# One softmax over all edges in layer 1 of a four-layer graph network, in place of scans over groups of edges

## The chip, the cores and the metric

The kernel runs on one core of a Trainium2 chip. Its metric is the device time of one execution in microseconds (us); for the kernel before the median of three runs is 5487.14 us (5481.05 to 5491.3). The engines are called by the profile's names: PE (TensorE: matrix products), PEld (its weight loads), DVE (VectorE), ACT (ScalarE), POOL (GpSimd), SP (the queue that issues most plain transfers). PE's clock is granted at one of two levels, 1.2 GHz (shown as 0.50) and 2.4 GHz (1.00).

## The reference

Four graph layers over 50000 nodes with 64 features and 50000 edges, each followed by a residual sum and a layer norm. Layer 1, which the change rewrites, is graph attention:

```python
sent  = nodes[senders]
edges = sent @ We_k + We_b
s_att = edges @ Ws_k + Ws_b
r_att = nodes[receivers] @ Wr_k + Wr_b
x = mish(s_att + r_att)                      # x * tanh(softplus(x))
logits  = x @ Wa_k + Wa_b
seg_max = segment_max(logits, receivers)
unnorm  = exp(logits - seg_max[receivers])
weights = unnorm / segment_sum(unnorm, receivers)[receivers]
out = segment_sum(weights * edges, receivers)
```

`segment_*` combines all edges with one receiver. Layers 0 and 2 sum messages by receiver with no softmax; layer 3 has a softmax over the edges of one source. The edges come sorted by receiver (`dst`); the kernel sorts a copy by source (`src`) for layer 3.

## The kernel before

The program is a row of phases, each a block with a barrier of all engines behind it, so nothing of one phase overlaps the next. Edges lie in 392 tiles of 128 (padded), taken in 98 groups of 4 tiles (512 edges). The phases are: load, fill and prepare (weights, counts, layer 0's product); `order_phase` and `merge_phase` for receivers (tables of which edge belongs to which node tile); `sum_phase` (layer 0, and the sort by source); `norm_phase`; **`gat_phase`** (layer 1); norm; `rel_phase` (layer 2); norm; order and merge for sources; `att_phase`, **`run_softmax_phase`** and **`weighted_phase`** (layer 3); norm.

Sums by node are made in 98 windows of 8 steps by `reduce_parts`. For a window SP loads 8 tiles of messages from DRAM (`load`), DVE makes eight 128x128 one-hot matrices (`hots`, L831), PE multiplies the messages by them into PSUM (`steps`, L865), and DVE adds the result to the accumulator in SBUF (`add`, L841). Ahead of a window's products `steps` calls `rouse` (L794), products of a matrix of zeros with 512 columns that add nothing; the first clears the bank, the others are there for PE's clock. `begin` issues 16 of them; `AWAKE` is 16 and `STIR` is 2. Half the windows of layers 0 to 2 run inside the loop over groups, the other half behind it (`remaining`, with 3 zero products a window, and 17 in the first and every 24th). In `weighted_phase` all 98 windows stand behind each other, with one zero product each, and POOL multiplies the loaded messages by the edges' softmax weights first (`weigh`, L824).

`gat_phase` before takes each group through a long pipeline. Every engine runs its stages in a written-out order (`in_turn`: at step s a stage with lag l works on group s-l). POOL gathers the rows of senders and receivers with eight indirect DMAs (L1047); three buffers, so the gather of group g waits for the turn of group g-3. PE turns the rows (`turn`, L1064), ACT copies them out (L1113), PE makes the preactivation (`preact`, L1074), and for pairs of groups ACT and DVE make mish (L1119, L1154, L1123, L1160, L1127, L1164 to L1168). Then features lie on partitions and edges along the row, and the softmax is an online one: `spread` makes on PE a row that tells which edge continues its predecessor's receiver (`keep`, L1083) and the logits, repeated over 65 partitions (L1089, L1090); `tops` scans the running maximum on DVE (L1177); ACT takes two exponentials (L1137, L1139); `weigh` scans the running weighted sum (L1192); `turn_back` turns the state back through the edge weights on PE (L1099) and `finish` divides (L1199, L1201). Only the last edge of each receiver counts in the sums (`rel_last`, made in `merge_phase` beside `rel_every`). Each PE stage is followed by two zero products (`stir`).

`run_softmax_phase` turns a [128, 392] table of logits into a [98, 4x128] layout in which edges lie in their sorted order, finds maximum and sum of each run with few scans over whole rows, and leaves the weights in `n.alpha`; `n.first` and `n.last` mark where runs begin and end.

Of the kernel before, what the change touches and what calls it, by code (L numbers as in the profile page):

```python
# [8 lines left out]
ALU = mybir.AluOpType  # L9
ACT = mybir.ActivationFunctionType  # L10
# [5 lines left out]
P = 128  # L16
# [945 lines left out]
def gat_phase(nc, n, rows, name):  # L962

    A = D + 1
    GOT, FEAT = 3, 9
    ctx, sb, ps, sem = phase(nc, name)
    with ctx:
        reduce = reduce_parts(nc, n, n.rel_last, name, sb, ps, sem)
        got = sb("got", [P, GOT, G, P])
        feat = sb("feat", [P, FEAT, E], F32)  # L970
# [3 lines left out]
        keep_s = sb("keep_s", [A, E])  # L974
        top = sb("top", [A, 2, E + 1])
        decay = sb("decay", [A, 2, E])
        weight = sb("weight", [A, 2, E])
        state = sb("state", [A, 2, E])
        inv_den = sb("inv_den", [P, 2, G])
        outs = sb("outs", [P, 4, G, D])  # L980
        turned = [ps(f"turned{m}", [P, G, P]) for m in range(2)]
        z_p = ps("z_p", [P, E])
        keep = ps("keep", [A, G, P])
        score_p = ps("score_p", [A, E])
        back = ps("back", [P, G, A])
# [14 lines left out]
        keep_made = sem("keep_made")  # L1000
        keep_copied = sem("keep_copied")
        score_made = sem("score_made")
        start_set = sem("start_set")
        top_step = sem("top_step")
        drop_made = sem("drop_made")
        below_made = sem("below_made")
        weight_made = sem("weight_made")
        decay_made = sem("decay_made")
        weighted = sem("weighted")
        scanned = sem("scanned")  # L1010
        back_made = sem("back_made")
        inv_made = sem("inv_made")
        outs_made = sem("outs_made")

        flat = lambda a: a.rearrange("p c e -> p (c e)")
        pairs = lambda stage: lambda g: stage(g // 2) if g % 2 else None
        block = ctx.enter_context(nc.Block())

        @block.sync
        def _(sp):  # L1020
            first = sp.alloc_register(f"{name}_first_sp")
# [7 lines left out]
            def load_rows(w):  # L1029
                for g in (2 * w, 2 * w + 1):  # L1030
                    sp.wait_ge(msgs_out[g % 4], 16 * (g // 4 + 1))
                reduce.load(sp, first, w)

            in_turn([(store_rows, 12), (pairs(load_rows), 14)])
            reduce.remaining(sp=sp, reg=first)
# [19 lines left out]
        def _(pe):  # L1055
            regs = [pe.alloc_register(f"{name}_slot{i}") for i in range(2 * WIN)]
            reduce.begin(pe)

            def turn(g):
# [6 lines left out]
                reduce.stir(pe, STIR)  # L1066


            def preact(g):
                half = slice(g % 2 * D, g % 2 * D + D)  # L1070
                pe.wait_ge(feat_made, g + 1)
                if g >= 2:
                    pe.wait_ge(z_copied, g // 2)
                pe.matmul(z_p[half, :], lhsT=n.score_w[:], rhs=feat[:, g % FEAT], start=True, stop=True).then_inc(z_made, 1)  # L1074
                reduce.stir(pe, STIR)


            def spread(g):
                half = slice(g % 2 * D, g % 2 * D + D)
                if g >= 1:  # L1080
                    pe.wait_ge(keep_copied, g)
                for c in range(G):
                    mm = pe.matmul(keep[:, c, :], lhsT=n.marks_dst[:, g, 1, c:c + 1].broadcast_to([P, A]), rhs=n.ident_b[:],  # L1083
                                   start=True, stop=True)
                mm.then_inc(keep_made, 1)
                pe.wait_ge(mish_made, g // 2 + 1)
                if g >= 1:
                    pe.wait_ge(below_made, g)
                pe.matmul(score_p[:], lhsT=n.wa[half, :], rhs=t[half, g // 2 % 2], start=True, stop=False)  # L1089
# [1223 lines left out]
```

## Time and profile before

| | us |
|---|---|
| median of three runs | 5487.14 (5481.05 to 5491.3) |
| the profiled execution's own time | 5512.13 |
| its span | 5510.4 |
| PE / PEld busy | 4180.5 (76%) / 3010.9 (55%) |
| DVE busy | 3403.6 (62%) |
| POOL busy | 2835.6 (51%) |
| ACT busy | 1145.2 (21%) |
| mean granted clock of PE | 0.763 |

Busy shares are means over the whole span; since phases don't overlap, each phase has its own limit and is read by itself.

### The profile page before, as it was taken

The page shows a single profiled execution, that of the slowest core. Times are in us where ns is not written, and L with a number is a line of the kernel's source. Part 1 is how long each engine was busy: PE and PEld are TensorE (multiplying, and loading weights), DVE is VectorE, ACT ScalarE, POOL GpSimd, SP SyncE. Part 2 cuts the span into 40 slices and gives each one's busy share as a digit, 9 for nine tenths or more (in the row PEclk, how much of TensorE's full clock was granted, in tenths as well). Part 3 has the DMA queues.
Part 4 walks back from the last instruction along what each step waited for, and adds up shares of the span by engine and source line. Part 5 has one row for each costly group of instructions (what it writes and reads, how often), then busy time and mean ns, then how long its engine had stood idle before and what let it go on. Part 6 is the DMA issues. An engine that isn't in the chain of part 4 may idle for free. (4 is left out here: it accounts for less than half of the span.)

```text
span 5510.4 us, 78172 instructions
## 1 busy us (share of the span) xinstructions
PE 4180.5 (76%) x24413; PEld 3010.9 (55%) x24413; DVE 3403.6 (62%) x7823; ACT 1145.2 (21%) x2547; POOL 2835.6 (51%) x2551
## 2 busy tenths in 40 slices
PE   6785666666678277777777787699985599997994
PEld 5674555555557023333333356588874366665994
DVE  8774555555555466777767756798876455123445
ACT  7683111111110322222222201211102011110002
POOL 0000777777760676666666400777722456561223
PEclk9898777777779567777777769899998666685555
DMA  4231111111113211111111113322224233341225
GB/s 112 62 94 55 38 37 37 39 36 37 37 43 83 106 33 41 40 39 39 41 41 39 33 44 94 110 70 70 69 77 139 77 91 93 91 102 43 71 71 122
DMA packets 364113, 357.90 MB, mean 65 GB/s; under 512 B 168432, under 2 KB 256034, under 8 KB 363738
## 3 DMA queue, kind: packets, MB, share of 16 engines
q1 hardware_dynamic: 225914, 236.54, 14.9%
q0 software_dynamic: 75264, 65.18, 6.3%
q10 hardware_dynamic: 62560, 51.34, 2.8%
q8 instruction: 215, 3.52, 0.3%
q14 instruction: 160, 1.31, 0.1%
HBM read 234.85 MB, written 130.78 MB: 66 GB/s over the span
## 5 line engine op out<-in xcount | busy, mean ns | idle before, releaser
L1047 POOL DMA_INDIRECT edges_got<-x,cols_dst x784 | 876.4, 1118 | 392.8 <-issue 226.3
L794 PE MATMUL edges_sums<-zero_b 128*128 128x512 bf16 x1658 | 556.3, 441 | 179.7 <-PEq L62 132.6
L865 PEld LDWEIGHTS edges_sums<-edges_win,edges_step_hot 128*128 128x128 f32 x4704 | 586.3, 196 | 45.1 <-issue 8.0
L865 PE MATMUL edges_sums<-edges_win,edges_step_hot 128*128 x4704 | 572.2, 276 | 5.5 <-DVE edges_step_hot L831 3.0
L1432 POOL DMA_INDIRECT edges_got<-x,cols_src x392 | 406.1, 1036 | 274.7 <-PE edges_turned L1457 140.8
L2200 POOL TENSOR_TENSOR acc<-acc,norm_inv 128x896 f32<-128x896 f32 x76 | 153.5, 2033 | 712.9 <-DVE norm_inv L2149 537.5
L1267 POOL DMA_INDIRECT edges_got<-x,cols_dst x392 | 444.9, 1135 | 123.7 <-issue 119.3
L735 POOL DMA_INDIRECT sorted_src<-edges_moved,edges_place x392 | 441.6, 1126 | 123.5 <-issue 122.4
L935 POOL DMA_INDIRECT edges_got<-y,cols_dst x392 | 399.8, 1020 | 166.0 <-issue 166.0
L642 DVE CUSTOM_DVE_ANT_0 edges_picked<-edges_found,edges_lo_hot 128x256 bf16<-128x256 f32 x392 | 165.0, 421 | 436.7 <-DMA sorted_src<-edges_moved,edges_place 430.2
L794 PEld LDWEIGHTS edges_sums<-zero_b 128*128 128x128 bf16 x1658 | 154.4, 112 | 504.2 <-issue 447.9
L1295 PE MATMUL edges_msg<-rel_w,edges_parted_t 128*128 128x256 f32 x1568 | 361.1, 384 | 6.7 <-DVE edges_picked L1345 0.6
L1099 PE MATMUL edges_back<-edge_w,edges_state 65*128 65x65 f32 x784 | 145.0, 345 | 290.8 <-DVE edges_outs L1201 290.3
L865 PEld LDWEIGHTS sums_sums<-sums_win,sums_step_hot 128*128 128x128 f32 x1568 | 353.4, 331 | 9.0 <-issue 0.3
L689 PE MATMUL edges_found<-edges_free_hi,edges_hi_turned 98*128 98x256 bf16 x784 | 307.0, 397 | 62.5 <-DVE edges_free_lo L633 61.8
L865 PE MATMUL sums_sums<-sums_win,sums_step_hot 128*128 x1568 | 341.4, 412 | 0.0
L841 DVE TENSOR_TENSOR acc<-acc,edges_sums 128x512 f32 x294 | 201.0, 684 | 218.3 <-PE edges_sums L865 209.2
L1295 PEld LDWEIGHTS edges_msg<-rel_w,edges_parted_t 128*128 128x128 f32 x1568 | 291.7, 191 | 53.5 <-issue 17.1
L1540 DVE TENSOR_SCALAR edges_hot<-edges_kinds,part 100x512 bf16<-100x512 bf16 x196 | 69.1, 393 | 406.3 <-PE edges_msg L1472 402.2
L1099 PEld LDWEIGHTS edges_back<-edge_w,edges_state 65*128 65x128 f32 x784 | 135.5, 258 | 332.9 <-issue 332.3
L689 PE MATMUL edges_found<-edges_free_lo,edges_hi_turned 98*128 98x256 bf16 x784 | 312.4, 403 | 0.0
L680 PE MATMUL edges_keys<-ident_b,hi 128*128 128x128 bf16 x392 | 73.1, 265 | 306.1 <-DVE edges_place L652 306.1
(391 smaller groups left out, 8531.7 us busy)
## 6 DMA issues: line engine op xcount, KB each, us to landing
edges_win<-msgs SPq DMA_DIRECT2D x294, 256.0 KB
x<-acc ACTq DMA_DIRECT2D x84, 448.0 KB
msgs<-edges_outs SPq DMA_DIRECT2D x294, 128.0 KB, 1.7
edges_keys<-step_keys SPq DMA_DIRECT2D x98, 256.0 KB
sums_win<-msgs SPq DMA_DIRECT2D x98, 256.0 KB
edges_got<-x,cols_dst POOLq DMA_INDIRECT x1176
prepare_xin<-xpad SPq DMA_DIRECT2D x98, 128.0 KB, 2.2
y<-prepare_yw SPq DMA_DIRECT2D x98, 128.0 KB, 1.7
```

The costliest lines, as they stand in the source:

```text
L642: nc.vector.tensor_tensor_reduce(picked[:, c], found[s % slots][:, c], lo_hot[:, s, c], 1.0, 0.0, ALU.mult, ALU.add, base[:, s, c:c + 1])
L689: mm = pe.matmul(found[s % slots][:, c, :], lhsT=hi_turned[:, s, 2 * c + h, :], rhs=part[:, s, h, :], start=(h == 0 and part is free_hi), ...
L735: pool.indirect_dma_start(out=table, out_offset=bass.IndirectOffsetOnAxis(ap=place[:, s, c:c + 1], axis=0), in_=moved[:, s, c, :], in_offs ...
L794: pe.matmul(bank, lhsT=n.zero_b[:], rhs=n.zero_b[:, 0:1].broadcast_to([P, WIN * D]), start=True, stop=False, skip_group_check=True)
L841: nc.vector.tensor_tensor(to, to, sums[w % 2][:], ALU.add).then_inc(added, 1)
L865: mm = pe.matmul(rows_of(sums[w % 2])[:, bass.ds(at[WIN + i], D)], lhsT=hot[:, w % 2, i, :], rhs=rows_of(win[:, w % SLOTS])[:, bass.ds(at[ ...
L935: pool.indirect_dma_start(out=got[:, m, c, :], out_offset=None, in_=rows, in_offset=bass.IndirectOffsetOnAxis(ap=n.cols_dst[:, g, 0, c:c + ...
L1047: pool.indirect_dma_start(out=got[:, m, c, end * D:(end + 1) * D], out_offset=None, in_=rows, in_offset=bass.IndirectOffsetOnAxis(ap=n.col ...
L1099: mm = pe.matmul(back[:, c, :], lhsT=state[:, g % 2, c * P:(c + 1) * P], rhs=n.edge_w[:], start=True, stop=True)
L1267: pool.indirect_dma_start(out=got[:, m, c, :], out_offset=None, in_=rows, in_offset=bass.IndirectOffsetOnAxis(ap=n.cols_dst[:, g, 0, c:c + ...
L1295: mm = pe.matmul(msg[g % 2][:, c].rearrange("p l d -> p (l d)"), lhsT=parted_t[:, g % 2, half, c * P:(c + 1) * P], rhs=n.rel_w[:, half].re ...
L1432: pool.indirect_dma_start(out=got[:, g % GOT, c, :], out_offset=None, in_=rows, in_offset=bass.IndirectOffsetOnAxis(ap=n.cols_src[:, g, c: ...
```

## The change

1. `gat_phase` keeps gather, turn, preact and mish. The scans, the `keep` rows, the turn back, the window sums and all zero products leave it. New are `sent` (PE: the edge features, four products a group), `add_own` (DVE: adds the bias and makes the message), `score` (PE: one logit per edge, four products with one column a group) and `copy_score` (ACT, to `n.score`). `z_p` gets two banks, `feat` keeps two buffers of nine.
2. Behind it run `run_softmax_phase` and `weighted_phase` for layer 1 too, with all 98 windows.
3. `weighted_phase`, now used by layers 1 and 3, issues 4 zero products in a window, and 17 in windows 0, 24, 48, 72 and 96.
4. `order_phase` and `merge_phase` for receivers no longer make `last_key`, the mark rows and `rel_last`; they make `n.first` and `n.last`. A few small tables of weights change shape.

```diff
 def gat_phase(nc, n, rows, name):
-        reduce = reduce_parts(nc, n, n.rel_last, name, sb, ps, sem)
...
-            in_turn([(store_rows, 12), (pairs(load_rows), 14)])
-            reduce.remaining(sp=sp, reg=first)
+            in_turn([(store_rows, 4)])
...
+            def sent(g):
                 if g >= 2:
+                    pe.wait_ge(outs_made, g - 1)
                 for c in range(G):
+                    mm = pe.matmul(sent_p[g % 2][:, c, :], lhsT=feat[0:D, g % 2, c * P:(c + 1) * P], rhs=n.edge_w[:],
                                    start=True, stop=True)
+                mm.then_inc(sent_made, 1)
+            def score(g):
                 pe.wait_ge(mish_made, g // 2 + 1)
...
+                    mm = pe.matmul(score_p[g % 2][:, c:c + 1], lhsT=t[half(g), g // 2 % 2, c * P:(c + 1) * P],
+                                   rhs=n.wa[half(g), :], start=True, stop=True)
+                mm.then_inc(score_made, 1)
+            in_turn([(turn, 1), (preact, 2), (sent, 2), (score, 7)])
...
-            in_turn([(copies, 1), (copy_keep, 7), (pairs(add_bias), 2), (pairs(exp_z), 3), (pairs(denominator), 4), (exps, 8)])
+            in_turn([(copies, 1), (pairs(add_bias), 2), (pairs(exp_z), 3), (pairs(denominator), 4), (copy_score, 7)])
...
+            in_turn([(add_own, 3), (pairs(clamp), 3), (pairs(double), 4), (pairs(activate), 5)])
@@ weighted_phase
-            in_turn([(lambda w: reduce.steps(pe, regs, w), 0)], WINDOWS)
+            in_turn([(lambda w: reduce.steps(pe, regs, w, AWAKE if w % 24 == 0 else STIR + 1), 0)], WINDOWS)
@@ merge_phase
-                for to, (_, keys) in zip(rel_p, tables):
-                    for q in range(4):
-                        pe.matmul(to[:, h, 0:HALF], lhsT=keys[:, q, :], rhs=at[:, q, part], start=(q == 0), stop=False)
-                        pe.matmul(to[:, h, 0:HALF], lhsT=wide[:], rhs=past[:, q, part], start=False, stop=(q == 3))
+                for q in range(4):
+                    pe.matmul(rel_p[:, h, 0:HALF], lhsT=n.every_key[:, q, :], rhs=at[:, q, part], start=(q == 0), stop=False)
+                    pe.matmul(rel_p[:, h, 0:HALF], lhsT=wide[:], rhs=past[:, q, part], start=False, stop=(q == 3))
@@ build
         gat_phase(nc, n, n.x1, "edges1")
+        run_softmax_phase(nc, n, None, "runs1")
+        weighted_phase(nc, n, "sums1")
```

PE's order in the loop of `gat_phase` before, one step of it (a step without a window's sums; `edges_turned` is `turn`, `edges_z_p` `preact`, `edges_back` `turn_back`, `edges_keep` and `edges_score_p` `spread`):

```order
L1064 MATMUL edges_turned<-ident,edges_got 128x128 x4
L794 MATMUL edges_sums<-zero_b 128x512 x2
L1074 MATMUL edges_z_p<-edges_feat,score_w 64x512
L794 MATMUL edges_sums<-zero_b 128x512 x2
L1099 MATMUL edges_back<-edge_w,edges_state 128x65 x4
L794 MATMUL edges_sums<-zero_b 128x512 x2
L1083 MATMUL edges_keep<-ident_b,marks_dst 65x128 x4
L1089 MATMUL edges_score_p<-edges_t,wa 65x512
L1090 MATMUL edges_score_p<-ones,wa_b 65x512
L794 MATMUL edges_sums<-zero_b 128x512 x2
```

The same place now, and the last steps of the loop with the start of the softmax phase behind it:

```order
L1037 MATMUL edges_turned<-ident,edges_got 128x128 x4
L1045 MATMUL edges_z_p<-edges_feat,score_w 64x512
L1053 MATMUL edges_sent_p<-edge_w,edges_feat 128x64 x4
L1063 MATMUL edges_score_p<-wa,edges_t 128x1 x4
L1045 MATMUL edges_z_p<-edges_feat,score_w 64x512
L1053 MATMUL edges_sent_p<-edge_w,edges_feat 128x64 x4
L1063 MATMUL edges_score_p<-wa,edges_t 128x1 x24
L966 UNCONDITIONAL_BRANCH
L1533 UNCONDITIONAL_BRANCH
L1543 MATMUL runs_turned<-ident,score 98x128 x4
```

A step has four kinds of products left and no zero products; behind the last gathered group stand the `score` products of seven groups.

DVE's order in the same loop now, for one pair of groups (L1108 is `clamp`, L1114 `double`, L1118 to L1122 `activate`, L1128 `add_own`):

```order
L1128 TENSOR_TENSOR edges_outs<-edges_sent_p,edge_b 128x256
L1114 SCALAR_TENSOR_TENSOR edges_t<-edges_u 128x512
L1128 TENSOR_TENSOR edges_outs<-edges_sent_p,edge_b 128x256
L1108 TENSOR_SCALAR edges_u<-edges_z 128x512
L1118 RECIPROCAL edges_u<-edges_u 128x512
L1119 TENSOR_TENSOR edges_t<-edges_t,edges_z 128x512
L1122 TENSOR_TENSOR edges_t<-edges_t,edges_u 128x512
```

Before, the same pair also had two maximum scans, two state scans, eight other row operations, two divisions, and a window's one-hots and add.

## Rows read from the trace of the kernel before

**Rows 1.** Stretches: us, busy (and instructions) by engine, then PEclk, DMA share, GB/s.

```profile
1858.00:3130.00 1272.00, 948.05 (x3482) 425.69 (x3482) 839.30 (x1105) 280.70 (x501) 876.37 (x784) 0.75 0.16 38
...
3300.00:3400.00 100.00, 88.93 (x657) 73.92 (x657) 61.47 (x68) 0.00 (x0) 0.00 (x0) 1.00 0.32 89
...
5100.00:5200.00 100.00, 100.00 (x457) 97.58 (x456) 49.57 (x54) 0.00 (x0) 27.86 (x27) 0.50 0.26 72
```

**Rows 2.** Groups by line: gathers of layers 1 and 2 (busy, mean ns | idle).

```profile
L1047 POOL DMA_INDIRECT edges_got<-x,cols_dst x784 | 876.4, 1118 | 392.8 <-issue 226.3 <-PE edges_turned L1064 162.4 <-POOLq L62 4.1
...
L1267 POOL DMA_INDIRECT edges_got<-x,cols_dst x392 | 444.9, 1135 | 123.7 <-issue 119.3 <-POOLq L62 4.4
```

**Rows 3.** Timeline of POOL, start of layer 1 (start, us, line, [idle before]).

```profile
1859.14 1.08 POOL L1047 DMA_INDIRECT edges_got<-x,cols_dst  x1 [4.12 <-POOLq L62]
...
1906.05 1.21 POOL L1047 DMA_INDIRECT edges_got<-x,cols_dst  x1 [0.30 <-issue]
...
1919.28 1.00 POOL L1047 DMA_INDIRECT edges_got<-x,cols_dst  x1 [0.30 <-issue]
...
1921.88 1.43 POOL L1047 DMA_INDIRECT edges_got<-x,cols_dst  x1 [0.30 <-issue]
...
1947.24 1.62 POOL L1047 DMA_INDIRECT edges_got<-x,cols_dst  x1 [0.30 <-issue]
```

**Rows 4.** Timeline of DVE in the same stretch.

```profile
1905.70 0.69 DVE L1160 SCALAR_TENSOR_TENSOR edges_t<-edges_u 128x512 f32<-128x512 f32 x1 [8.83 <-ACT edges_u L1123]
...
1917.82 3.35 DVE L1164 RECIPROCAL edges_u<-edges_u 128x512 f32<-128x512 f32 x1
...
1921.76 0.69 DVE L1168 TENSOR_TENSOR edges_t<-edges_t,edges_u 128x512 f32<-128x512 f32 x1
```

**Rows 5.** Timeline of PE and PEld at the low clock, layers 1 and 3.

```profile
1871.15 1.12 PE L1064 MATMUL edges_turned<-ident,edges_got 128*128 128x128 f32 x4 [7.05 <-DMA edges_got<-x,cols_dst]
...
1883.30 1.97 PE L1074 MATMUL edges_z_p<-edges_feat,score_w 128*64 128x512 f32 x2
...
5009.48 0.50 PEld L1469 LDWEIGHTS edges_msg<-node_w,edges_feat 64*128 64x128 f32 x2
```

**Rows 6.** Timeline of PE, first windows of layer 3's weighted sums.

```profile
5071.12 5.51 PE L794 MATMUL sums_sums<-zero_b 128*128 128x512 bf16 x17 [1.90 <-PEq L62]
...
5078.35 0.39 PE L794 MATMUL sums_sums<-zero_b 128*128 128x512 bf16 x1
...
5084.96 0.64 PE L794 MATMUL sums_sums<-zero_b 128*128 128x512 bf16 x1
...
5088.70 0.63 PE L794 MATMUL sums_sums<-zero_b 128*128 128x512 bf16 x1
```

**Rows 7.** Timeline of PE, layer 1's windows behind its loop.

```profile
3347.59 3.87 PE L794 MATMUL edges_sums<-zero_b 128*128 128x512 bf16 x17 [0.34 <-issue]
...
3353.03 0.81 PE L794 MATMUL edges_sums<-zero_b 128*128 128x512 bf16 x3
...
3355.41 0.81 PE L794 MATMUL edges_sums<-zero_b 128*128 128x512 bf16 x3
...
3358.33 0.82 PE L794 MATMUL edges_sums<-zero_b 128*128 128x512 bf16 x3 [0.37 <-issue]
```

**Rows 8.** Timeline of DVE: last operations of layer 1, `att_phase` and layer 3's sums.

```profile
3424.97 0.69 DVE L841 TENSOR_TENSOR acc<-acc,edges_sums 128x512 f32 x1 [5.20 <-PE edges_sums L865]
...
5019.80 0.57 DVE L1565 SCALAR_TENSOR_TENSOR score<-score 128x392 f32<-128x392 f32 x1
...
5439.98 0.69 DVE L841 TENSOR_TENSOR acc<-acc,sums_sums 128x512 f32 x1 [3.04 <-PE sums_sums L865]
```

**Rows 9.** Timeline of DVE and PE in order and merge for receivers.

```profile
499.43 1.06 DVE L1771 TENSOR_TENSOR order_dst_fields<-order_dst_edges 98x512 f32<-98x512 int32 x1
...
524.32 0.52 PEld L1876 LDWEIGHTS merge_dst_rel_p<-merge_dst_at,last_key_dst 98*128 98x128 f32 x2
...
530.01 2.79 PE L1879 MATMUL merge_dst_row_p<-merge_dst_past,ones 98*1 98x392 f32 x8
```

More of the change, by code:

```diff
@@ L973, in gat_phase @@
         t = sb("t", [P, 2, E])
[L974 to L979, printed above, removed]
         outs = sb("outs", [P, 4, G, D])
         turned = [ps(f"turned{m}", [P, G, P]) for m in range(2)]
[L982 to L985, printed above, removed]
+        z_p = [ps(f"z_p{m}", [P, E]) for m in range(2)]
+        sent_p = [ps(f"sent_p{m}", [P, G, D]) for m in range(2)]
+        score_p = [ps(f"score_p{m}", [P, G]) for m in range(2)]
         gathered = [sem(f"gathered{m}") for m in range(GOT)]
@@ L1027, in store_rows @@
                              rows_of(outs[:, g % 4])).then_inc(msgs_out[g % 4], 16)
[L1029 to L1032, printed above, removed]
-            in_turn([(store_rows, 12), (pairs(load_rows), 14)])
-            reduce.remaining(sp=sp, reg=first)
+            in_turn([(store_rows, 4)])
+            for m in range(4):
+                sp.wait_ge(msgs_out[m], 16 * len(range(m, NG, 4)))
         @block.gpsimd
@@ L1092, in spread @@
-                reduce.stir(pe, STIR)
-            def turn_back(g):
-                pe.wait_ge(scanned, g + 1)
-                if g >= 1:
-                    pe.wait_ge(outs_made, g)
-                for c in range(G):
-                    mm = pe.matmul(back[:, c, :], lhsT=state[:, g % 2, c * P:(c + 1) * P], rhs=n.edge_w[:], start=True, stop=True)
-                mm.then_inc(back_made, 1)
-                reduce.stir(pe, STIR)
-            in_turn([(turn, 1), (preact, 2), (turn_back, 10), (spread, 7), (pairs(lambda w: reduce.steps(pe, regs, w, AWAKE if w % 8 == 0 else 0)), 16)])
@@ L1730, in order_parts @@
     other, kind = (SRC, T16) if by_dst else (DST, T200)
-    fields = 5 if by_dst else 1
+    fields = 3 if by_dst else 1
     edges = [sb(f"edges{m}", [QA, 4, P, 4], I32) for m in range(3)]
-    f = sb("fields", [QA, 5, 4, P])
+    f = sb("fields", [QA, 3, 4, P])
+    same = sb("same", [QA, 4, P])
     parts_i = sb("parts_i", [QA, 2, 4, P], I32)
@@ L1831, in merge_phase @@
     KEYS = STEPS // 7
-    tables = [(n.rel_every, n.every_key)] + ([(n.rel_last, n.last_key)] if by_dst else [])
     ctx, sb, ps, sem = phase(nc, name)
@@ L1847, in merge_phase @@
         of_node = sb("of_node", [1, WINDOWS, WIN])
-        rel_p = [ps(f"rel_p{m}", [P, 2, 512]) for m in range(2)]
+        rel_p = ps("rel_p", [P, 2, 512])
         row_p = ps("row_p", [1, 2, 512])
@@ L2240, in build @@
         n.cols_src = sb("cols_src", [P, NG, G], I32)
-        n.marks_dst = sb("marks_dst", [P, NG, 3, G], BF16)
+        n.kinds_dst = sb("kinds_dst", [P, NG, G], BF16)
+        n.first = sb("first", [QA, 4, P])
+        n.last = sb("last", [QA, 4, P])
+        n.score = sb("score", [P, ROOM])
+        n.alpha = sb("alpha", [P, ROOM])
         n.falls = sb("falls", [1, 1], I32)
@@ L2279, in build @@
         norm_phase(nc, n, n.x3, None, PAD, "norm2")
-        with ExitStack() as runs:
-            n.first = runs.enter_context(nc.sbuf_tensor("first", [QA, 4, P], F32))
-            n.last = runs.enter_context(nc.sbuf_tensor("last", [QA, 4, P], F32))
-            order_and_merge(nc, n, SRC, "src")
-            n.score = runs.enter_context(nc.sbuf_tensor("score", [P, ROOM], F32))
-            n.alpha = runs.enter_context(nc.sbuf_tensor("alpha", [P, ROOM], F32))
-            att_phase(nc, n, n.x3, "edges3")
-            run_softmax_phase(nc, n, 1e-12, "runs3")
-            weighted_phase(nc, n, "sums3")
+        order_and_merge(nc, n, SRC, "src")
+        att_phase(nc, n, n.x3, "edges3")
+        run_softmax_phase(nc, n, 1e-12, "runs3")
+        weighted_phase(nc, n, "sums3")
         norm_phase(nc, n, out, None, N_NODES, "norm3")
```

172 lines of the change are left out of this document (50 added, 122 removed).

## The prediction

> **What bounds the kernel now.** I first cut the span into its phases with the table of stretches, since the phases don't overlap and a share of the whole span says little. Two phases matter. Layer 1's loop over groups lasts from 1858 to 3130, and in it PE is busy for 948 us, POOL for 876 and DVE for 839 of 1272, at a mean clock of 0.75: nothing is full, three engines wait for each other in turn [rows 1]. The table of groups says what POOL, the engine that feeds the loop, waits for: its 784 gathers take 876.4 us, 226.3 us are the gaps between two issues, and 162.4 us are waits for PE to have turned an older group [rows 2]. So the loop is 162 us longer than POOL needs, because the pipeline of scans behind it is slower. Behind the loop stand 49 windows of sums to the last add at 3424.97 [rows 8].
>
> The second phase is layer 3's weighted sums, 98 windows from 5071.12 to the add that ends at 5440.67 (5439.98 + 0.69), 369.6 us [rows 6, 8]. There PE is busy 100% at a granted clock of 0.50, while the same window products in layer 1's tail run at 1.00 with PE 89% busy [rows 1]. The difference to be seen in the two timelines is the zero products: one a window in layer 3, three in the tail. In layer 3 the clock does rise during the 17 zeros at the start (the next window begins after 7.23 us, and its zero product takes 0.39), and three windows later a window takes 3.73 (5084.96 to 5088.70) [rows 6]. In the tail a window with three zeros takes 2.92 (3355.41 to 3358.33), or 2.38 (3353.03 to 3355.41) right behind a window of 17 zeros, which took 5.44 [rows 7]. PE's idle time of 0.37 in the 2.92 is "issue": the sequencer, which also loads 16 registers a window, is late, and has caught up behind 17 zeros. So 2.38 is PE's own time and 2.92 the sequencer's.
>
> **Tables for receivers.** DVE loses four row operations ahead of the transposes in `order_phase`, the first of 1.06 us [rows 9]; the four that it gains stand behind the point that PE waits for, beside transposes and ACT's copies, so I count 4 us as gained (0 to 4). In `merge_phase` the 16 pairs of `rel_last` products last from 524.32 to 530.01, 5.7 us, in each of two halves [rows 9], and they stand on the chain to DVE: 11 us. With two DVE operations less, 16 us in all.
>
> **Layer 1's loop.** POOL's gathers are unchanged. Undisturbed, one starts every 1.30 us (1.00 and a gap of 0.30), so 784 take 1019 us. DVE stretches some of them: 1.21 where L1160 runs beside it, 1.43 and 1.62 where the products that end with L1168 do; the 3.35 us of the reciprocal L1164 leave the gather at 1919.28 at 1.00 [rows 3, 4]. Per pair of groups that is 0.2 plus 0.4 to 0.6, so 0.64 to 0.83 us, from the operations that stay. In the whole loop, with all operations, the mean is 1118 ns [rows 2], 0.12 above 1.00, or 1.9 us a pair. I take 1.0 us a pair, near the lower bound since most of the operations leave: 49 us, loop 1068 us. Bounds: 1056 (0.75 a pair), and 1137 at the pace of layer 2's gathers, (444.9 + 123.7) / 392 = 1.45 us [rows 2].
>
> A rule of the Trainium skill speaks against this: "SBUF — State Buffer", section "SBUF: two separate sides", says that a GpSimd-issued DMA, whose descriptors software writes, is locked out for the whole of a VectorE operation that holds their shared port. The rows bear out part of that: gathers are stretched by 0.2 to 0.6 us, less than the operations last, and not at all by the reciprocal. Stretched by their whole length, four row operations a pair of at most 0.69 us [rows 4] would add up to 2.8 us a pair, 137 us, a loop of 1156; that is rival (a).
>
> Does POOL really run free? It waits for the turn three groups back, and PE's step has now no zero products, so it will mostly be at the low clock. At it a turn takes 1.12 and a preactivation 1.97; `sent` and `score` are eight passes each, bound by weight loads of 0.25 (0.50 for two) [rows 5], so 2 each: 7.1 us a group against 10.7 of gathers. DVE has about 7 us a pair (3.35, four of at most 0.69, two `add_own`), ACT less. So the waits of 162 us go, and nothing is late in their place; that is what covers the new `sent`, `add_own`, `score` and `copy_score`. Without that cover the loop would go at PE's pace.
>
> Behind the last gather there is no cover: landing (1.8 us: the eighth gather ends at 1869.3, its turn begins at 1871.15 [rows 3, 5]), then the turn, two steps of preact, sent and score with mish behind them, and, since ACT takes its stages in written order, exponential and denominator each a step late, the reciprocal of 3.35, two products, and two groups of scores. I add 25.5 us (17 if nothing queues, 28 at most). So the loop lasts 1068 + 1.8 + 25.5 = 1095.
>
> **Softmax over all edges.** From the last operation of `att_phase` (5019.80 + 0.57) to the first zero product of the sums is 50.8 us [rows 6, 8], barriers included; layer 1 pays the same.
>
> **Weighted sums, twice.** 17 zeros take 5.44 and 3 take 2.38 with PE never idle, so a zero product costs 0.22 at the high clock [rows 7], and I estimate 0.44 at the low one. A window of four: 2.38 + 0.22 = 2.60 if PE binds, 2.92 + 0.22 = 3.14 if the sequencer does and pays in full; I take 2.95, the sequencer's time and a little, since the added product fills idle time. The first window begins with 16 more zeros: 7.23 + 3.5 = 10.7. Then 93 windows at 2.95 (274) and four of 17 zeros at 5.44 (22): 307 us, with the loads, POOL's weighting (27.86 us for 27 windows) and DVE's work (61.47 us of 100 in the tail) beside it [rows 1]. Layer 3 gains 369.6 - 307 = 63.
>
> **The sum.** Layer 1 from its first gather, 1859.14 [rows 3], to the end of its last add, 3425.66 [rows 8], is 1566.5 us. It becomes 1095 + 51 + 307 = 1453, a gain of 113. With 63 and 16: 192 us. The profiled execution's own time is 5512.1, so 5320; the median of the runs is 0.45% below the profiled one (5487.1), and scaled likewise it is **5296 us**.
>
> **Rivals.** (a) The gathers go at layer 2's pace, or DVE's operations stretch them by their whole length: 1137 to 1156 for 1068, so 5365 to 5385. For it: layer 2 gathers the same rows with DVE beside it, at 1.45. Against: the gathers of 1.00 to 1.62 stand in this very loop, beside operations that stay.
> (b) PE keeps the loop at its old pace. The loop's gathers lasted 1265 (876.4 + 226.3 + 162.4 [rows 2]); 197 us more than forecast give 5492, no change. For it: the 162 us were waits for PE, and PE loses its zeros and so its clock. Against: 7.1 of 10.7 us, and the first groups, when PE does little else, at an unbroken 1.30.
> (c) Slower: four zeros a window do not hold the clock in the weighted sums, where POOL's step stands in the loop. Then they only cost: 3.73 + 3 x 0.44 = 5.05 a window instead of 2.95. Over 186 windows that is 391 us and the time some 5685. It decides from 92 slow windows on (192 / 2.1), one of the two phases and no more. For it: layer 3's clock fell within three windows of the start. Against: three zeros hold it at 1.00 through the tail [rows 1], and every 24th window has 17.
> (d) The change does nothing for layer 1: 98 windows and a phase of 51 us stand where 49 windows stood. The sum has this in it, 1453 against 1566; with the pace of (a) layer 1 still gains 44.
>
> **Chances and range.** Forecast 0.75; (a) 0.10; (b) 0.05; (c) in both phases 0.07, in one of them 0.03 (about 5490). So faster 0.87, no change 0.05, slower 0.08, where 0.2% (11 us) is about what a measurement of this kernel tells from no change. The unknown costs, taken to their bounds: gathers -12 to +69, windows of both phases -65 to +35, tail -8 to +3. They will not all stand at one end; 5240 to 5375 holds the forecast and the nearer end of (a).
>
> **What would show it.** POOL with no wait for PE and a mean gather of about 1.06 us; the loop's last gather about 1068 us after its first; PEclk 0.5 to 0.7 in the loop and 1.00 in both sums; window starts 2.9 to 3.0 apart; both sums about 307 us. Wrong would be a POOL row with waits on `turn`, gathers of 1.1 or more, or PEclk 0.50 in the sums with 5 us a window.

## The result and the profile after

The changed kernel takes 5265.38 us (median of four runs, 5233.57 to 5280.17); the kernel before took 5487.45 beside it (5481.05 to 5491.3). The ratio is 0.9588, 95% interval 0.9546 to 0.963: 4.1% faster. The forecast was 5296 with a range of 5240 to 5375.

The profiled executions differ by more, 5512.13 to 5233.57, since the one of before was its slowest and the one of after its fastest. Phase by phase (first instruction of a phase to the first of the next, from the timelines):

| us | forecast | before | after | gain |
|---|---|---|---|---|
| tables for receivers | -16 | 63.2 | 47.3 | 15.8 |
| layer 1, first gather to last add | 1453 | 1566.5 | 1407.5 | 159 |
| attention phase of layer 3 (code unchanged) | 0 | 686 | 652 | 34 |
| layer 3's weighted sums | 307 | 370 | 302 | 68 |
| everything | 5320 | 5512.1 | 5233.6 | 278.5 |

Layer 1's loop in the changed kernel, in the table of stretches (us, busy and instructions of PE, PEld, DVE, ACT, POOL; PEclk, DMA share, GB/s), and POOL's group of gathers (busy, mean ns | idle, what ended it):

```profile
2100.00:2500.00 400.00, 220.91 (x836) 143.99 (x836) 121.36 (x134) 66.89 (x133) 307.38 (x305) 0.54 0.15 38
```

```profile
L1023 POOL DMA_INDIRECT edges_got<-x,cols_dst x784 | 793.4, 1012 | 242.6 <-issue 238.5 <-POOLq L62 4.1
```

The line answers to that of L1047 [rows 2]: the 162.4 us of waits for PE are gone, and the mean gather fell from 1118 to 1012 ns. POOL now waits for nothing but its own issue; PE runs at half clock (0.54) and is idle nearly half of the time. What it waits for stands in its timeline of one pair (start, us, line, tile [idle before, what ended it]):

```profile
2304.43 1.12 PE L1037 MATMUL edges_turned<-ident,edges_got 128*128 128x128 f32 x4 [5.43 <-DMA edges_got<-x,cols_dst]
...
2314.93 1.11 PE L1037 MATMUL edges_turned<-ident,edges_got 128*128 128x128 f32 x4 [4.77 <-DMA edges_got<-x,cols_dst]
2315.97 1.97 PE L1045 MATMUL edges_z_p<-edges_feat,score_w 128*64 128x512 f32 x2
2317.87 1.97 PE L1053 MATMUL edges_sent_p<-edge_w,edges_feat 64*128 64x64 f32 x8
2319.64 1.81 PE L1063 MATMUL edges_score_p<-wa,edges_t 64*128 64x1 f32 x8
```

A group's step takes 6.5 us at the low clock (2314.93 to 2321.45; the forecast counted 7.1), a group's gathers 10.5, and each step begins with a wait of about 5 us for landed rows. That is the picture of a loop that its gathers set.

The end of the loop, in the timelines of POOL, DVE and ACT:

```profile
2870.17 1.00 POOL L1023 DMA_INDIRECT edges_got<-x,cols_dst  x1 [0.30 <-issue]
...
2887.28 3.35 DVE L1118 RECIPROCAL edges_u<-edges_u 128x512 f32<-128x512 f32 x1 [0.79 <-ACT edges_u L1090]
...
2894.74 0.26 ACT L1094 ACTIVATE score<-edges_score_p,wa_b 128x4 f32<-128x4 f32 x1 [0.62 <-PE edges_score_p L1063]
```

From 1839.20 (first gather) to 2871.17 the gathers take 1032 us, and the tail behind them 23.8. Both weighted sums in the table of stretches; these lines answer to layer 3's at 0.50 [rows 1]:

```profile
2944.00:3247.00 303.00, 282.47 (x2006) 228.66 (x2041) 222.51 (x196) 0.00 (x0) 110.87 (x98) 0.99 0.31 86
...
4861.00:5162.00 301.00, 281.54 (x2006) 228.29 (x2039) 221.67 (x196) 0.00 (x0) 113.90 (x98) 1.00 0.31 87
```

Windows with four zeros in PE's timeline, layer 1 (where it says x3, one of the four records is missing): 2.6 us behind the 33 zeros of the start, later 2.65 to 3.12, the longer ones with idle time that ends in "issue":

```profile
2955.46 1.03 PE L794 MATMUL sums_sums<-zero_b 128*128 128x512 bf16 x3
...
2958.06 1.03 PE L794 MATMUL sums_sums<-zero_b 128*128 128x512 bf16 x4
...
2992.58 1.04 PE L794 MATMUL sums_sums<-zero_b 128*128 128x512 bf16 x4
...
2995.58 1.04 PE L794 MATMUL sums_sums<-zero_b 128*128 128x512 bf16 x4 [0.23 <-issue]
...
2998.70 0.81 PE L794 MATMUL sums_sums<-zero_b 128*128 128x512 bf16 x3 [0.35 <-issue]
```

### The profile page after: what moved, and what is told of

The parts are those of the page before. It is cut to its first block and busy times, and to the rows that moved or that the text cites. A ratio compares the mean times of both kernels' runs of the same rounds, so it can differ in the third digit from the quotient of the medians.

```text
span 5231.9 us, 76334 instructions
## 1 busy us (share of the span) xinstructions
PE 3706.3 (71%) x23857; PEld 2882.3 (55%) x24143; DVE 2989.8 (57%) x7089; ACT 1017.1 (19%) x2350; POOL 2879.3 (55%) x2649
## 5 line engine op out<-in xcount | busy, mean ns | idle before, releaser
L1023 POOL DMA_INDIRECT edges_got<-x,cols_dst x784 | 793.4, 1012 | 242.6 <-issue 238.5
L1193 POOL DMA_INDIRECT edges_got<-x,cols_dst x392 | 450.5, 1149 | 123.4 <-issue 119.3
L824 POOL TENSOR_TENSOR sums_win<-sums_win,alpha 128x512 f32<-128x512 f32 x196 | 224.8, 1147 | 515.4 <-DMA sums_win<-msgs 515.2
L1037 PE MATMUL edges_turned<-ident,edges_got 128*128 128x128 f32 x392 | 109.3, 434 | 548.0 <-DMA edges_got<-x,cols_dst 548.0
L1128 DVE TENSOR_TENSOR edges_outs<-edges_sent_p,edge_b 128x256 f32<-128x256 f32 x98 | 41.6, 424 | 720.4 <-PE edges_sent_p L1053 720.4
L865 PEld LDWEIGHTS edges_sums<-edges_win,edges_step_hot 128*128 128x128 f32 x3136 | 386.7, 194 | 29.6 <-issue 6.3
L865 PE MATMUL edges_sums<-edges_win,edges_step_hot 128*128 x3136 | 375.3, 273 | 12.6 <-issue 2.9
L1037 PEld LDWEIGHTS edges_turned<-ident,edges_got 128*128 128x128 f32 x392 | 70.1, 217 | 557.1 <-DMA edges_got<-x,cols_dst 557.1
L865 PE MATMUL sums_sums<-sums_win,sums_step_hot 128*128 x3136 | 370.8, 271 | 0.0
L831 DVE TENSOR_TENSOR sums_step_hot<-iota_p,rel_every 128x1024 f32<-128x1024 f32 x196 | 325.7, 1663 | 2.0 <-PEq L62 2.0
L2080 ACT ACTIVATE norm_sq<-acc 128x896 f32<-128x896 f32 x112 | 105.8, 948 | 1015.8 <-DVE norm_eps L2044 991.0
```

What stands on the lines that cost most here:

```text
L824: nc.gpsimd.tensor_tensor(rows, rows, n.alpha[:, bass.ds(e, WIN)].unsqueeze(2).broadcast_to([P, WIN, D]), ALU.mult).then_inc(weighed, 1)
L831: nc.vector.tensor_tensor(hot[:, w % 2], n.iota_p[:].unsqueeze(1).broadcast_to([P, WIN, P]), rel, ALU.is_equal).then_inc(step_hots_made, 1)
L865: mm = pe.matmul(rows_of(sums[w % 2])[:, bass.ds(at[WIN + i], D)], lhsT=hot[:, w % 2, i, :], rhs=rows_of(win[:, w % SLOTS])[:, bass.ds(at[ ...
L1023: pool.indirect_dma_start(out=got[:, m, c, end * D:(end + 1) * D], out_offset=None, in_=rows, in_offset=bass.IndirectOffsetOnAxis(ap=n.col ...
L1037: mm = pe.transpose(turned[g % 2][:, c, :], got[:, g % GOT, c, :], n.ident[:])
L1193: pool.indirect_dma_start(out=got[:, m, c, :], out_offset=None, in_=rows, in_offset=bass.IndirectOffsetOnAxis(ap=n.cols_dst[:, g, 0, c:c + ...
```

## The experiments

**Theory.** POOL's gathers set layer 1's loop, PE's clock is hidden there, and DVE stretches single gathers a little; zero products hold PE's clock in the weighted sums, and that is all that layer 3's sums gained. **Rivals:** the zeros only fill idle time; PE still sets the loop; DVE locks gathers out for its operations' whole length. The 34 us of the attention phase had no theory before; the one formed on seeing them is that its clock wanders whatever the change. Phases of the profiled runs, and medians of four runs each, with the ratio to the kernel before on the same chip:

| kernel | loop | sums, layer 1 | attention | sums, layer 3 | median | ratio, interval |
|---|---|---|---|---|---|---|
| changed kernel | 1057 | 303 | 652 | 302 | 5265.38 | 0.9588, 0.9546 to 0.963 |
| one zero in both sums | 1059 | 369 | 688 | 366 | 5381.5 | 0.9787, 0.9748 to 0.9826 |
| before + zeros alone | 1565 with sums | - | 655 | 303 | 5432.04 | 0.9898, 0.9852 to 0.9945 |
| two zeros | 1057 | 302 | 655 | 302 | 5252.53 | 0.957, 0.9529 to 0.9611 |
| one zero, rare bursts | 1059 | 369 | 691 | 370 | 5390.0 | 0.9813, 0.9788 to 0.9839 |
| zeros in the loop | 1072 | 303 | 674 | 303 | 5272.03 | 0.9617, 0.9597 to 0.9637 |
| more products | 1072 | 303 | 688 | 303 | 5278.03 | 0.9621, 0.9603 to 0.9638 |
| thin rows | 1042 | 302 | 672 | 303 | 5249.21 | 0.9561, 0.9529 to 0.9594 |
| half the gathers | 573 | 303 | 670 | 303 | 4771.79 | 0.8709, 0.869 to 0.8727 |
| attention, ten zeros | 1057 | 303 | 604 | 303 | 5191.49 | 0.945, 0.9414 to 0.9486 |
| attention, eight zeros | 1061 | 303 | 604 | 304 | 5185.35 | 0.9461, 0.9445 to 0.9477 |
| attention, one zero | 1057 | 303 | 629 | 305 | 5210.72 | 0.9497, 0.9474 to 0.952 |

### Zeros in the weighted sums

One zero a window again:

```diff
-            in_turn([(lambda w: reduce.steps(pe, regs, w, AWAKE if w % 24 == 0 else STIR + 1), 0)], WINDOWS)
+            in_turn([(lambda w: reduce.steps(pe, regs, w), 0)], WINDOWS)
```

> The changed kernel, with one zero product a window again in both weighted sums. Theory (the zeros hold TensorE's clock, and that alone is what layer 3's sums gained): both sums run at a granted clock of 0.50 and last about 370 us each, what layer 3's took before, instead of 303 and 302; so +135 us, about 5400. Rival (zeros only fill idle time, and the gain has another source, such as the order of DVE's or POOL's work): both sums stay at 302 to 310 us and the time at 5265. Layer 1's loop stays at 1057 us by either.

The stretch behind layer 1's first windows, and layer 3's phase:

```profile
3050.00:3319.00 269.00, 263.71 (x1201) 262.32 (x1224) 130.77 (x143) 0.00 (x0) 72.90 (x70) 0.50 0.25 68
...
4964.00:5329.00 365.00, 353.15 (x1649) 347.19 (x1682) 181.26 (x196) 0.00 (x0) 102.66 (x98) 0.53 0.26 71
```

Both sums are back at the old pace and clock; they take 130 us more, as the theory had it. The rival, idle time only, is out. By the ratios the whole costs 0.0199 x 5487 = 109 us; the rest of the 135 lies within the intervals.

The kernel before with the opposite edit (the + line above taken out, the - line put in), so zeros in layer 3's sums and nothing else:

> The kernel before, with only the zero products of the change in layer 3's weighted sums. Theory: that phase goes from 370 to 302 us, nothing else moves, 5487 - 68 = 5419. Rival: the phase gains only together with the rest of the change; then it stays at 370 and the time at 5487. The attention phase of layer 3, whose code the change leaves alone, lasted 686 us in the kernel before and 652 in the changed one: if that gain belongs to the changed layer 1, it stays near 686 here; if it is a wandering of the clock, it may lie anywhere between, or beyond.

Layer 3's sums in the table of stretches:

```profile
5033.00:5334.00 301.00, 281.36 (x2006) 228.13 (x2038) 221.27 (x195) 0.00 (x0) 108.92 (x98) 1.00 0.31 87
```

The phase falls from 370 to 303, with nothing else of the change present: the zeros alone make that gain. The ratio gives 56 us (30 to 81 by its interval). And the attention phase, in a program whose layer 1 is that of before, lasts 655.

Two zeros (`STIR - 1` for `STIR + 1`):

> The changed kernel, with two zero products a window in both weighted sums instead of four (every 24th window still has 17). If the clock holds at 1.00 and PE's sequencer, which loads 16 registers a window, sets the pace: windows stay 2.9 us apart, both sums at about 302, no change from 5265. If the clock holds and PE's own time sets the pace: 2 x 0.22 us a window less, 40 us a phase, 5185. If two zeros do not hold the clock: windows of 3.73 + 0.44 = 4.2 us, some 115 us more a phase, about 5500. I expect the first, with doubt whether two are enough.

Layer 3's sums in the table of stretches:

```profile
4862.00:5163.00 301.00, 242.37 (x1820) 210.17 (x1855) 222.22 (x196) 0.00 (x0) 113.59 (x98) 0.99 0.31 87
```

PE has 39 us less to do than with four (242.37 against 281.54), and the phase is as long. The timeline shows what ends the windows:

```profile
5002.39 0.38 PE L794 MATMUL sums_sums<-zero_b 128*128 128x512 bf16 x1 [0.82 <-DVE acc L841]
...
5005.07 0.60 PE L794 MATMUL sums_sums<-zero_b 128*128 128x512 bf16 x2 [0.57 <-issue]
...
5008.03 0.60 PE L794 MATMUL sums_sums<-zero_b 128*128 128x512 bf16 x2 [0.63 <-issue]
```

Windows are 2.7 to 3.0 apart. The idle time of the whole phase ahead of the zeros, in the table of groups (busy, mean ns | idle, what ended it):

```profile
L794 PE MATMUL sums_sums<-zero_b 128*128 128x512 bf16 x252 | 73.3, 390 | 59.3 <-issue 47.9 <-DVE acc L841 6.1 <-POOL sums_win L824 3.1
```

Most of it ends in "issue", little in DVE or POOL. So PE's own products are not the pace; that the sequencer is, as the forecast read it, rests on these rows. Zeros up to that pace are free.

One zero, but 17 in every 24th window (`0` for `STIR + 1`):

> The changed kernel, with 17 zero products in every 24th window of both weighted sums and one in the others, where it has four in the others. Two in the others held the clock at 1.00; one in all, without the 17, left it at 0.50 after the first windows. Theory (it is the zeros of each window that hold the clock, and a burst lasts three windows or so): both sums lie near the 366 to 369 us of one zero throughout, less some 5 to 15 us for the windows behind each burst: 350 to 365, time 5265 + 105 to 125, some 5380. Rival (a burst every 24 windows is enough): 302, 5265.

Two stretches of layer 1's sums:

```profile
3050.00:3150.00 100.00, 92.88 (x475) 87.91 (x485) 53.09 (x57) 0.00 (x0) 32.80 (x29) 0.62 0.26 74
3150.00:3315.00 165.00, 159.51 (x763) 151.89 (x778) 79.50 (x86) 0.00 (x0) 45.08 (x42) 0.56 0.24 66
```

369 and 370 us: the bursts lift the clock here and there (0.62, 0.56 for 0.50) and gain nothing in time; even my 5 to 15 us were too much. It is the steady zeros that hold it.

### Layer 1's loop

Zero products on PE, ahead of the transposes and of `sent`:

```diff
+                rouse(pe, n, flat(turned[g % 2][:]), 2 * STIR)
                 pe.wait_ge(gathered[g % GOT], 128 * (g // GOT + 1))
...
+                for _ in range(4 * STIR):
+                    pe.matmul(flat(sent_p[g % 2][:]), lhsT=n.zero_b[:], rhs=n.zero_b[:, 0:1].broadcast_to([P, G * D]), start=True,
+                              stop=False, skip_group_check=True)
```

> The changed kernel, with zero products put back into layer 1's loop: four of 512 columns ahead of each group's transposes and eight of 256 ahead of the sent rows, 1.8 us a group at the high clock and 3.5 at the low one. Theory (POOL's gathers set the loop, 10.5 us a group, and PE's clock is hidden): PEclk in the loop rises from 0.53, or if it does not, PE takes up to 7.1 + 3.5 = 10.6 us a group; the loop stays at 1057 us (1050 to 1070) and the time at 5265. Rival (PE still sets the pace, as in the kernel before): the loop moves by more than 30 us, down if the clock rises (every PE step is then shorter), up towards 1200 if it does not.

POOL's gathers and a stretch of the loop:

```profile
L1023 POOL DMA_INDIRECT edges_got<-x,cols_dst x784 | 804.5, 1026 | 242.8 <-issue 238.7 <-POOLq L62 4.1
```

```profile
2100.00:2500.00 400.00, 276.20 (x1271) 151.85 (x1272) 117.17 (x129) 66.67 (x132) 308.69 (x300) 0.72 0.17 37
```

The clock rises to 0.72 and the loop does not get shorter; POOL again never waits for PE. It gets 15 us longer, 2 more than I allowed: 11 in the gathers (mean 1026 for 1012 ns) and 3 in the tail. The 11 are clear of noise: in the seven kernels with the changed kernel's loop the gathers last 1031 to 1033 us, first to last. The 3 are not, since the tails of these kernels differ by as much (23.6 to 26.6). DVE has the same operations as before this edit. The timelines of POOL and DVE show where such time comes from:

```profile
2311.43 1.47 POOL L1023 DMA_INDIRECT edges_got<-x,cols_dst  x1 [0.30 <-issue]
...
2317.12 1.00 POOL L1023 DMA_INDIRECT edges_got<-x,cols_dst  x1 [0.30 <-issue]
2318.43 1.49 POOL L1023 DMA_INDIRECT edges_got<-x,cols_dst  x1 [0.30 <-issue]
```

```profile
2308.14 3.35 DVE L1122 RECIPROCAL edges_u<-edges_u 128x512 f32<-128x512 f32 x1
2311.41 0.63 DVE L1123 TENSOR_TENSOR edges_t<-edges_t,edges_z 128x512 f32<-128x512 f32 x1
...
2318.35 0.69 DVE L1118 SCALAR_TENSOR_TENSOR edges_t<-edges_u 128x512 f32<-128x512 f32 x1
```

Each long gather starts just behind a DVE row operation (2311.43 behind 2311.41, 2318.43 behind 2318.35) and is about 0.48 longer, a little less than what was left of that operation (0.61 in both cases). In the changed kernel the same products start 0.10 us behind a gather's start, and that gather takes 1.00 (POOL, then DVE):

```profile
2302.03 1.00 POOL L1023 DMA_INDIRECT edges_got<-x,cols_dst  x1 [0.30 <-issue]
```

```profile
2302.13 0.63 DVE L1119 TENSOR_TENSOR edges_t<-edges_t,edges_z 128x512 f32<-128x512 f32 x1
2302.79 0.69 DVE L1122 TENSOR_TENSOR edges_t<-edges_t,edges_u 128x512 f32<-128x512 f32 x1
```

So what counts in this loop is whether an operation is running as a gather begins. Counted over all 784 gathers in the same timelines: in the changed kernel 78 begin while a clamp, a doubling or a product runs, and these carry 12.1 us above 0.998 each; the other 706 carry none, among them 103 that begin beside a reciprocal and 28 beside `add_own`. With PE's zeros 87 gathers begin so, with 19.8 us, and four more, which begin up to 0.05 us ahead of the product behind the reciprocal, carry 2.1. So 9.8 of the 11 us lie in gathers that meet such an operation. That PE's zeros shifted DVE's operations there is argued.

Where the line runs is not settled. In the kernel before, the gather of 1.62 at 1947.24 [rows 3] begins 0.13 us ahead of a product, and is longer by the product's whole length (DVE):

```profile
1947.37 0.62 DVE L1165 TENSOR_TENSOR edges_t<-edges_t,edges_z 128x512 f32<-128x512 f32 x1
```

Four more products a pair on DVE:

```diff
+                for i in range(4):
+                    dve.wait_ge(idle_made, 4 * w + i + 1)
+                    nc.vector.tensor_tensor(idle[:, 2], idle[:, 0], idle[:, 1], ALU.mult).then_inc(idle_made, 1)
```

> The changed kernel, with four more products of 128x512 on DVE (0.69 us each, on tiles of their own, used by nothing) behind each pair's last product. They take 2.8 us of DVE time a pair, which has 21 us. Theory (a row operation of DVE stretches the gather beside it by a part of a microsecond, and how much depends on where in the gather it falls): a pair loses 0.3 us at the rate measured in the changed kernel (0.28 a pair with its own operations) to 0.8 at the rate of my forecast (0.2 an operation), so the loop goes from 1057 to 1072 to 1096. Rival (a DVE operation locks the gather out for its whole length): 2.8 us a pair, 1190. Rival (DVE does not matter to the gathers): 1057.

POOL's gathers in the table of groups:

```profile
L1025 POOL DMA_INDIRECT edges_got<-x,cols_dst x784 | 802.4, 1023 | 242.8 <-issue 238.7 <-POOLq L62 4.1
```

196 more operations cost the gathers 9 us (802.4 against 793.4), 0.05 us each; the loop is 15 us longer, the tail with the last pair's four products among it. 137 us was the price by whole lengths: that rival is out, and my own 0.2 an operation is too high as well. How four products in a row meet the gathers (DVE, then POOL):

```profile
2312.88 2.86 DVE L1128 TENSOR_TENSOR edges_idle<-edges_idle 128x512 f32<-128x512 f32 x4
```

```profile
2313.40 1.04 POOL L1025 DMA_INDIRECT edges_got<-x,cols_dst  x1 [0.30 <-issue]
2314.75 1.14 POOL L1025 DMA_INDIRECT edges_got<-x,cols_dst  x1 [0.31 <-issue]
```

Two gathers begin beside them, with some 0.17 and 0.27 us left of one product, and lose 0.04 and 0.14. So it is in the changed kernel too: 52 of the 78 gathers are stretched, each by the rest of the operation less 0.13 us; for the others the rest is too short or the operation begins with the gather. The Trainium skill, "SBUF — State Buffer", section "A bandwidth-pool intuition that's wrong (but worth ruling out)", has it that a GpSimd-issued transfer beside a VectorE copy is blocked until the operation's end and some 115 ns. The rows agree that the gather waits for the operation that runs, so the price is a rest and not the whole length that rival (a) took; the 115 ns on top do not show.

The rest of one operation is not always all. In the kernel before, where DVE's operations follow each other more closely, L1160 starts before L1181 has ended, and a gather that begins beside L1181 waits for both (POOL, then DVE):

```profile
2199.62 1.67 POOL L1047 DMA_INDIRECT edges_got<-x,cols_dst  x1 [0.30 <-issue]
```

```profile
2199.13 0.69 DVE L1181 TENSOR_TENSOR edges_decay<-edges_decay,edges_top 65x512 f32<-65x512 f32 x1
2199.74 0.68 DVE L1160 SCALAR_TENSOR_TENSOR edges_t<-edges_u 128x512 f32<-128x512 f32 x1
```

0.20 us are left of L1181, and the gather loses 0.67: the time to the end of L1160, 0.80, less 0.13.

DVE's five row operations of a pair on 4 columns for 512:

```diff
-                nc.vector.reciprocal(u[:, w % 2], u[:, w % 2]).then_inc(inv_den_made, 1)
+                nc.vector.reciprocal(u[:, w % 2, 0:4], u[:, w % 2, 0:4]).then_inc(inv_den_made, 1)
```

and likewise the clamp, `double` and the two products.

> The changed kernel, with DVE's five row operations of each pair in layer 1's loop (clamp, double, reciprocal, two products) on 4 of the 512 columns; the logits of the other columns are left out of this, PE, ACT and the gathers do what they did. Theory (what stands above 1.30 us a gather in the loop is DVE's row operations beside some of them): the gathers' mean goes from 1012 ns to 1000 and the first to the last from 1032 us to 1019 to 1025; the reciprocal's 3.3 us leave the tail as well, so the loop goes from 1057 to 1040 to 1050. Rival (the 12 ns above 1.00 have another source, such as the stores or the add on DVE that reads PSUM): the gathers' mean stays at 1010 to 1014 ns, and the loop shortens by the tail's 4 us only.

The same row of this kernel:

```profile
L1023 POOL DMA_INDIRECT edges_got<-x,cols_dst x784 | 782.7, 998 | 242.6 <-issue 238.5 <-POOLq L62 4.1
```

The floor: 782.7 us of gathers, mean 998 ns. What DVE's row operations cost the changed kernel's gathers is 793.4 - 782.7 = 10.7 us, 0.22 a pair, where the forecast had 1.0. The loop is 15 us shorter, the other 4 in the tail.

Half the gathers from the fourth group on:

```diff
-                for end in range(2):
+                for end in range(2 if g < GOT else 1):
...
-                pe.wait_ge(gathered[g % GOT], 128 * (g // GOT + 1))
+                pe.wait_ge(gathered[g % GOT], 128 + 64 * (g // GOT))
```

> The changed kernel, with layer 1's loop gathering only the receivers' rows of each group, four gathers instead of eight, from the fourth group on; the senders' half of the tile keeps old rows, so the layer's values are left out of this. It shows what stands next behind the gathers. Theory: POOL needs 4 x 1.3 = 5.2 us a group, PE at the low clock 7.1 (my count: turn 1.12, preactivation 1.97, sent and score 2 each); PE becomes the bound, the loop lasts 98 x 7.1 + 27 = 723 us, and the time is 4930. If PE's pace is 10 us or more a group, the cover that my forecast rested on was thin: the loop stays above 1000. If PE is quicker than 5.2 us a group: 540.

The same row, and a stretch of the loop:

```profile
L1023 POOL DMA_INDIRECT edges_got<-x,cols_dst x404 | 420.0, 1040 | 127.0 <-issue 120.4 <-POOLq L62 4.1 <-PE edges_turned L1037 2.4
```

```profile
1900.00:2300.00 400.00, 369.25 (x1633) 244.05 (x1632) 234.58 (x259) 131.33 (x261) 309.45 (x298) 0.65 0.21 49
```

573 us where I expected 723, not far from the 540 of a PE that is quicker than the gathers. POOL waits for PE 2.4 us in all. PE, 92% busy, keeps up with 5.4 us a group (543 us from the first gather to the last, less 24 gathers at 1.30, over 95 groups). At the low clock its step took 6.5; here the clock is 0.65. So the cover over `sent` and `score` was thicker than my 7.1 of 10.7, and is nearly used up at half the gathers.

### The attention phase of layer 3

Ten zeros a group:

```diff
-                stir(1)
+                stir(2)
...
-                stir(STIR)
+                stir(STIR + 2)
...
-                rouse(pe, n, rows_of(spread[w % 2]), AWAKE if w % 16 == 2 else STIR)
+                rouse(pe, n, rows_of(spread[w % 2]), AWAKE if w % 16 == 2 else STIR + 2)
```

> The changed kernel, with ten zero products a group instead of five in the attention phase of layer 3, which lasted 652 us at granted clocks of 0.67 to 0.79, PE busy over 90% of most of it. Theory (PE's clock sets this phase, and its wandering is what made 686 and 652 of the same code): the clock comes near 1.00; PE's other 506 us shrink to between 374 (if all of it goes with the clock) and 506, the zeros take about 980 x 0.22 = 216; the phase lasts 590 to 650 and differs less from run to run. Rival (ten do not hold the clock either): they cost 490 x 0.4 = about 200 us more, 850. Rival (POOL's gathers set it): no change, 652.

Eight (`stir(2)` likewise, `STIR + 1` in both other places):

> The changed kernel, with eight zero products a group in the attention phase of layer 3 instead of five. With ten the granted clock was 1.00 from the second stretch on, PE still 98% busy, the phase 604 us and the time 5191. If eight hold the clock too: 196 zeros fewer at 0.25 us, 49 us less, 555 us by PE's time; POOL's gathers need 412 + 139 = 551, so 555 to 575 and a time of some 5150. If eight do not hold it: the clock wanders as with five, and the phase lasts 652 + 3 x 98 x 0.4 = 770 us.

One, that of `expand` (both `stir` lines taken out, `1` for `AWAKE if w % 16 == 2 else STIR`, so the bursts of 16 in every 16th window go as well):

> The changed kernel, with one or two zero products a group in the attention phase of layer 3 (those of the expand step alone) instead of five. With five the phase lasted 652 to 688 us at 0.62 to 0.79, with eight and ten 604 at 1.00. If PE's work at the granted clock sets the phase: some 400 zeros fewer at 0.42 save 165 us, and the clock falls to 0.50, where the other 506 us of PE (measured at 0.74) become at most 750; between 560 and 780. If it is near 604 or less, the zeros in this phase only cost, and something else than PE's clock sets 604; if it is over 690, the clock is worth more than the zeros cost.

The phase in the table of stretches: kernel before, changed kernel (both five zeros), then eight, then one, each from its own table; last, one stretch with ten:

```profile
4335.00:5020.00 685.00, 656.48 (x4884) 422.01 (x4884) 243.77 (x839) 89.11 (x294) 406.11 (x392) 0.67 0.35 91
```

```profile
4160.00:4810.00 650.00, 600.34 (x4799) 396.18 (x4884) 241.09 (x838) 89.10 (x294) 409.42 (x392) 0.75 0.36 96
```

```profile
4157.00:4759.00 602.00, 577.00 (x5171) 369.51 (x5171) 243.52 (x838) 89.12 (x294) 412.93 (x392) 0.97 0.41 103
```

```profile
4153.00:4780.00 627.00, 597.22 (x4361) 452.40 (x4410) 239.94 (x838) 89.11 (x294) 419.83 (x392) 0.50 0.39 99
```

```profile
4300.00:4450.00 150.00, 148.56 (x1368) 97.09 (x1391) 91.05 (x312) 23.39 (x78) 111.48 (x103) 1.00 0.41 109
```

Mean clock 0.67 and 0.75 over the same code, 0.97 with eight zeros, 0.50 with one. The lengths go with it: with five zeros 652 to 691 over the nine kernels of the table and the kernel before, 604 with eight and with ten, 629 with one. Five is the worst of the four counts: it pays for the zeros and gets the clock only at times. With one the phase is within my 560 to 780 and says that the five of the code cost at least what they bring. With eight I expected 555 to 575 and got 604, as with ten: the 196 zeros less save nothing. PE's row says 96% busy in both (577 and 579 of 602 us). What sets the pace there, I did not settle; POOL's gathers, at 413 us of 602, wait 53 us for PE and the rest for their own issue. One row points at the sequencer, as in the sums: ahead of the zeros' weight loads PEld idles 35.4 us to "issue" with ten and 56.1 with eight, so part of the zeros that were taken out had filled time in which nothing else was issued.

With eight zeros the kernel takes 5185 us, 5.4% under the kernel before; with ten the ratio is the same within the intervals (0.945 to 0.9461), and these two are the fastest full versions here. The four runs with eight lie within 13 us, those of the changed kernel within 47.

## Why the prediction came out right, and where it was off

- **Tables for receivers**, -16: measured -15.8.
- **The loop is POOL's**: right. No wait for PE in the row, the loop no shorter with a faster PE clock, and little over half its length with half the gathers. Rival (b), 5492, is out. PE's step was over-counted (7.1 a group at the low clock; measured 6.5, and 5.4 at a clock of 0.65 with half the gathers), which was on the safe side.
- **The stretch by DVE**, the step that failed in size: "I take 1.0 us a pair" gave 49 us; measured 10.7, 0.22 a pair. The lower bound, 0.64 to 0.83, took the few long gathers of the loop's start as if every pair met them so; 1.9 is a mean over all operations of the old loop, where gathers take up to 2.06 us. In the changed loop a gather is held where an operation runs as it begins, and loses the rest of that operation less 0.13. Of the 196 operations of the 49 pairs only 78 run as a gather begins: 37 first products, 28 clamps, 9 second products, 4 doublings. They follow the landing of the gathers themselves, which may be why they fall at a few places in a gather; that is argued. This is 36 us of the 45 by which layer 1 came out below 1453 (gathers 1032 for 1068). Rival (a) is out with it.
- **The tail**, 1.8 + 25.5: measured 23.8. **Softmax**, 50.8: 49.6 (2895.00, ACT's last score, to the sums' first zero at 2944.57).
- **The sums**, 307 each: 302.1 and 300.9, first zero to last add. That the zeros hold the clock, that they alone make layer 3's gain, and that PE's own products do not set the 2.9 us a window are each shown by a run; that the sequencer sets them is read from idle time that ends in "issue". Rival (c) was wrong: two zeros are enough, one is not.
- **Rival (d)**: layer 1 gained 159 us in the profiled runs; with one zero in the new sums it takes 1475.6 us from first gather to last add, still 91 less than before.
- **Missing from the sum**: the attention phase, 686 to 652. No part of the change reaches it; the kernel before with zeros alone has 655, kernels with the new layer 1 up to 691. So I count it as chance and not as gain. It may be behind the spread of the changed kernel's runs, and behind its profiled run lying 32 us under its median; only profiled runs have phases, so this is not shown. Scaling the sum by the ratio of median to profiled run treated that spread as if it lay evenly over all phases.
- **Luck**: the phases in the sum gained 243 us in the profiled runs (15.8, 159 and 68) where the forecast had 192. The medians differ by 222. That the median came within 31 us of 5296, though the terms of the sum were 51 short, is in part luck.

## What to carry to other kernels

Decide for each phase whether PE's clock is on its path: where gathers set the pace PE may run at half clock for nothing, where PE is full the right number of zero products is worth up to a fifth of the phase, and a number in between can be worse than a single one. Zeros are free up to the pace of whatever else sets the window, here the sequencer's 2.9 us. A price for contention taken as a mean over one loop doesn't carry over to another, since it hangs on where the two kinds of work meet and on how closely the operations follow each other.

## What was not expected of the hardware

- Full use does not mean a full clock: PE busy 98% (263.71 of 269 us) ran at 0.50 with one zero product a window, and at 0.99 with two and 81% busy (242.37 of 301).
- Granted means between 0.62 and 0.79 in the stretches of a long phase (five zeros in attention) went with run-to-run spreads of 20 to 47 us over nine kernels; at a steady 0.50 or 1.00 the runs lay within 10 to 13. The kernel before, with five zeros too, had spreads of 10, 12, 29 and 35 us in four sets of runs, so that the one makes the other is not shown.
- An indirect gather waits for the rest, less 0.13 us, of a clamp, doubling or product of DVE that runs as it begins (1.47 and 1.49 for 1.00 us). In the changed loop it is not held by one that starts 0.10 us later (in the kernel before one 0.13 later did hold it), nor by a reciprocal of 3.35 us. Where operations overlap it waits for the second too (1.67).
